# A lead of one quarter for the products over their sums, three sets of arrays, and a tower for each tile, in a one-core recommendation kernel

## The chip, the core and the metric

The kernel runs on one core of a Trainium2 chip, in one launch. The metric is the device time of that launch in microseconds; the median of three runs is quoted, and beside it one profiled run with its span (first to last recorded instruction). The engines are TensorE (PE in the rows, PEld its weight loads), VectorE (DVE), ScalarE (ACT), GpSimd (POOL) and SyncE (SP, which here only issues DMAs). All data are float32.

## The reference

For each of 2048 batches, 39 rows of 32 numbers are looked up in 39 tables (`e`, batch x 39 x 32). Two interaction layers follow, then a small network with weights 208x512, 512x256 and 256x1:

```python
def _cin_layer(h0, h, W):                      # W reshaped to (fields of h0, fields of h, K)
    return jnp.einsum('bid,bjd,ijk->bkd', h0, h, Wr)
conv1 = _cin_layer(x, x, W1)                   # K = 128
hidden1, final1 = conv1[:, :64, :], conv1[:, 64:, :]
conv2 = _cin_layer(x, hidden1, W2)             # K = 128
z = jnp.sum(jnp.concatenate([final1, conv2], axis=1), axis=2)
h = jnp.concatenate([z, dense_ctx], axis=1)    # 192 + 16
h = jnp.maximum(h @ W_top1 + b_top1, 0.0)
h = jnp.maximum(h @ W_top2 + b_top2, 0.0)
y = h @ W_top3
```

## The kernel before, in words

**Tiles and quarters.** The batch is cut into 16 tiles of 128 batches and each tile into 4 quarters of 32 batches; n = 0..63 numbers the quarters, q = n mod 4. All engines run their own program, in order, and meet at semaphores. (t, q) below is quarter q of tile t.

**Data in.** GpSimd gathers 39 table rows per batch by 39 indirect DMAs a tile (L236) into one of two buffers `x_rows`; the gather of tile t waits until VectorE has turned the x of tile t-2 into `hx` (`turn_x`, L250) and that tile has been stored. SP writes `x_rows` to DRAM with fields in front (`store_x`, 12 DMAs a tile, L198), then reads it back as five arrays of 39 or 117 partitions x 1024 (`load_arrays`, 14 DMAs of 156 KB a quarter, L207): an array is the fields at several shifts, so that products of two arrays give all pairs of fields. SP's program is one queue in order: loads of q = 0, 1, 2, the store of the next tile, loads of q = 3 (STORE_AHEAD = 3).

**Products and sums (hidden1).** A quarter has seven chunks c = 0..6. ScalarE copies three of the five arrays into PSUM one after the other (`hold`, two PSUM buffers, L303 by the helper), VectorE multiplies a held array by one in SBUF (`multiply`, L267), in place or into one of two `pairs` buffers, and TensorE sums each product over pairs with 8 matmuls of 32 columns of weights by 256 (`sum_products`, L435; the profile records each float32 matmul as two). Arrays and products sit in 2 sets, used by turns: the loads of quarter n wait for the sums of n-2, array by array (L205). VectorE then turns the sums of quarter n-1 into `hx` (`turn_hidden`, L275) right after product c = 2 of quarter n.

**Gram steps.** For each group of four batches, TensorE multiplies hidden1 and x with x (`gram`, 8 matmuls of 128x160 a quarter in blocks of 3, 3 and 2, L450), and ScalarE copies the results out with four copies a block (`take_gram`) into `gram_h` and `gram_x`. The Gram steps of quarter n-1 stand on TensorE behind the sums c = 4 and c = 6 of quarter n. They use two PSUM banks `aux_ps` by turns, together with the tower. ScalarE also spreads x into `x_diag` in even quarters (`spread_x`, four copies).

**The tower.** For each round of two tiles (256 batches) TensorE runs z_step (20 matmuls of 128x64 by 256, L460, and 20 of 128x128 by 256, L465), top1_step (8, L478 and L479), top2_step (8, L488) and y_step (2, L496) between the sums of the second quarter of the next tile, n mod 8 = 1; ScalarE copies the results out or applies the Relu.

**ScalarE's order in quarter n:** hold(n,2), half of spread_x (even q), hold(n+1,0), the tower's copies, take_gram(n-1,0), hold(n+1,1), take_gram(n-1,1), take_gram(n-1,2), the other half of spread_x. A hold waits for the array's load and for the last product that reads the PSUM buffer.

## Time and profile before

| what | us |
|---|---|
| median of three runs | 1028.51 (1017.48 to 1028.59) |
| profiled execution, time | 1033.49 |
| profiled execution, span | 1031.7 |
| TensorE busy | 812.0 |
| VectorE busy | 601.0 |
| ScalarE busy | 587.5 |
| GpSimd busy | 589.1 |

A busy share is an average over the whole span; the first matmul of the products starts 64 us into it. The mean granted TensorE clock is 0.93 of full speed. Times in the rows below are in microseconds from the span's start.

### The profile page before, as it was taken

Reading aid. Unit: us, or ns where it says so; the run is one execution under the profiler, and the core shown is the slowest. Engines: PE = TensorE matmul, PEld = TensorE weight load, DVE = VectorE, ACT = ScalarE, POOL = GpSimd, SP = SyncE. Lnnn points to the kernel's source line nnn. Section 1 sums busy time; section 2 is a strip of 40 time slices with the busy share of each in tenths; the row PEclk is TensorE's granted clock in tenths of the full one; section 3 lists DMA queues with packets and bytes.
Section 4 is the critical chain, followed back from the end, with each engine's and each line's share of the span. In section 5 each row is a group of like instructions: output and inputs, shape, how many; then the busy total and the mean of one; then the engine's idle time right before and its main releaser. Section 6 shows DMA issues by size and latency. Waiting matters only on the chain.

```text
span 1031.7 us, 22597 instructions
## 1 busy us (share of the span) xinstructions
PE 812.0 (79%) x9120; PEld 509.0 (49%) x9120; DVE 601.0 (58%) x539; ACT 587.5 (57%) x1170; POOL 589.1 (57%) x628
## 2 busy tenths in 40 slices
PE   0047386999869986899869986999878995899978
PEld 0013153575536654475536653475545653475556
DVE  2046285828665485828856475827866385827740
ACT  0015375737664775737755674837755584837771
POOL 6777777776757557573757557673767547200000
PEclk9998697999989997999989998999989998999999
DMA  4277888857887688857887678867888578856700
GB/s 143 42 177 150 180 218 196 215 128 193 176 220 172 160 192 189 219 118 189 167 232 175 157 187 180 231 134 174 180 216 182 146 190 178 232 123 167 201 12 1
DMA packets 192860, 173.90 MB, mean 169 GB/s; under 512 B 146482, under 2 KB 157348, under 8 KB 192628
## 3 DMA queue, kind: packets, MB, share of 16 engines
q1 hardware_dynamic: 172516, 162.05, 63.5%
q0 software_dynamic: 19968, 10.26, 6.5%
q8 instruction: 72, 1.18, 0.5%
q14 instruction: 32, 0.26, 0.1%
q10 hardware_dynamic: 272, 0.14, 0.1%
HBM read 157.14 MB, written 15.21 MB: 167 GB/s over the span
## 4 chain that ended last, share of the span: by engine, by line
PE 40%; ACT 20%; SPq 9%; issue 9%; DMA 8%; DVE 7%; POOL 7%; ACTq 0%; DVEq 0%; POOLq 0%
PE hidden_ps L435 15%; PE aux_ps L450 9%; DMA array<-x_fields 7%; POOL x_rows L236 7%; PE aux_ps L465 7%; ACT gram_x L303 6%; SPq L198 6%; ACT held_ps L303 5%; ACT gram_h L303 5%; DVE array L267 5%; PE aux_ps L460 4%; SPq L207 3%; ACT x_diag L303 3%; PE aux_ps L488 3%; PE aux_ps L478 2%
## 5 line engine op out<-in xcount | busy, mean ns | idle before, releaser
L236 POOL DMA_INDIRECT x_rows<-in_tbl,ids_sb x624 | 588.9, 944 | 295.9 <-issue 186.5
L267 DVE TENSOR_TENSOR array<-held_ps,array 117x1024 f32<-117x1024 f32 (+1 forms) x320 | 376.2, 1214 | 322.9 <-ACT held_ps L303 309.9
L435 PE MATMUL hidden_ps<-array,w_pair 117*32 117x256 f32 (+1 forms) x5120 | 354.1, 400 | 120.1 <-DVE array L267 117.8
L303 ACT ACTIVATE held_ps<-array 117x1024 f32<-117x1024 f32 x192 | 195.8, 1020 | 239.9 <-DMA array<-x_fields 201.4
L435 PEld LDWEIGHTS hidden_ps<-array,w_pair 117*32 117x32 f32 (+1 forms) x5120 | 153.2, 114 | 264.6 <-issue 101.1
L450 PE MATMUL aux_ps<-x_diag,hx 128*128 128x160 f32 x1024 | 192.5, 336 | 77.9 <-ACT gram_x L303 77.7
L450 PEld LDWEIGHTS aux_ps<-x_diag,hx 128*128 128x128 f32 x1024 | 159.1, 208 | 133.3 <-ACT gram_x L303 84.0
L303 ACT ACTIVATE gram_h<-aux_ps 64x240 f32<-64x240 f32 (+1 forms) x384 | 131.1, 341 | 79.3 <-PE aux_ps L450 73.6
L435 PE MATMUL hidden_ps<-pairs,w_pair 117*32 117x256 f32 x2048 | 150.0, 403 | 8.1 <-DVE pairs L267 7.6
L267 DVE TENSOR_TENSOR pairs<-held_ps,array 117x1024 f32<-117x1024 f32 x128 | 153.1, 1196 | 4.6 <-DMA array<-x_fields 4.3
L303 ACT ACTIVATE gram_x<-aux_ps 64x240 f32<-64x240 f32 (+1 forms) x384 | 132.4, 345 | 4.5
L303 ACT ACTIVATE x_diag<-hx 32x640 f32<-32x640 f32 x128 | 101.8, 795 | 2.1
L435 PEld LDWEIGHTS hidden_ps<-pairs,w_pair 117*32 117x32 f32 x2048 | 67.2, 116 | 68.7 <-DVE pairs L267 20.0
L465 PE MATMUL aux_ps<-gram_h,w_second 128*128 128x256 f32 x320 | 71.2, 382 | 0.0
L465 PEld LDWEIGHTS aux_ps<-gram_h,w_second 128*128 128x128 f32 x320 | 60.1, 190 | 10.9 <-issue 3.1
L250 DVE STREAM_TRANSPOSE hx<-x_rows 128x1248 f32<-128x1248 f32 x16 | 37.9, 2369 | 36.8 <-DMA x_rows<-in_tbl,ids_sb 36.8
L275 DVE STREAM_TRANSPOSE hx<-hidden_ps 128x512 f32<-128x512 f32 x64 | 45.0, 703 | 23.6 <-PE hidden_ps L435 23.6
L359 ACT ACTIVATE top<-aux_ps,bias 128x256 f32<-128x256 f32 x48 | 20.2, 471 | 47.9 <-PE aux_ps L479 33.3
L460 PE MATMUL aux_ps<-gram_x,w_final 128*64 128x256 f32 x320 | 37.8, 393 | 9.0 <-ACT gram_x L303 9.0
L303 ACT ACTIVATE z<-aux_ps 128x256 f32<-128x256 f32 x8 | 3.1, 384 | 61.5 <-PE aux_ps L465 61.5
L460 PEld LDWEIGHTS aux_ps<-gram_x,w_final 128*64 128x64 f32 x320 | 22.9, 141 | 23.9 <-ACT gram_x L303 12.6
L488 PE MATMUL aux_ps<-top,wt 128*128 128x256 f32 x128 | 29.8, 386 | 0.9 <-ACT top L359 0.9
(20 smaller groups left out, 117.0 us busy)
## 6 DMA issues: line engine op xcount, KB each, us to landing
array<-x_fields SPq DMA_DIRECT2D x896, 156.0 KB
x_rows<-in_tbl,ids_sb POOLq DMA_INDIRECT x624
x_fields<-x_rows SPq DMA_DIRECT2D x64, 104.0 KB
x_fields<-x_rows SPq DMA_DIRECT2D x64, 76.0 KB
x_fields<-x_rows SPq DMA_DIRECT2D x64, 52.0 KB
w_second<-in_w_pairs SPq DMA_DIRECT2D x1, 1280.0 KB
w_final<-in_w_final SPq DMA_DIRECT2D x1, 640.0 KB
wt<-in_w_top SPq DMA_DIRECT2D x1, 512.0 KB
```

The costliest lines, as they stand in the source:

```text
L198: sp.dma_start(to[:, row:row + n, :], rows[:, f:f + n, :]).then_inc(stored[t % 2][q], 16)
L207: sp.dma_start(pairs[n % 2][m][s * FIELDS:(s + 1) * FIELDS, :], x_fields[t][q, offset:offset + FIELDS, :])\
L236: pool.indirect_dma_start(out=x_rows[p][:, f * DIM:(f + 1) * DIM], out_offset=None, in_=tables[f], in_offset=bass.IndirectOffsetOnAxis(ap= ...
L250: nc.vector.transpose(hx[p][:, :, HID:HID + FIELDS].rearrange("p (q l) f -> p f l q", q=QUARTERS), x_rows[p][:].rearrange("p (f l q) -> p ...
L267: nc.vector.tensor_tensor(bufs[into][0:rows, :], factor[0:rows, :], bufs[sbuf_m][0:rows, :], ALU.mult).then_inc(products, 1)
L275: nc.vector.transpose(out, hidden_ps[n % 2][:].rearrange("p (h l d) -> p h l d", h=KHALVES, d=DIM))\
L303: return nc.scalar.activation(out, in_, ACT.Copy)
L435: last = nc.tensor.matmul(hidden_ps[n % 2][KTILE * g:KTILE * (g + 1), h * half:(h + 1) * half], w_pair[0:rows, c, h * KTILE:(h + 1) * KTIL ...
L450: last = nc.tensor.matmul(bank[:, k * GCOLS:(k + 1) * GCOLS], hx[t % 2][:, l0 + k, :], x_diag[:, l0 + k, :, :, :].rearrange("p a g f -> p ...
L460: last = nc.tensor.matmul(bank[HID * half:HID * (half + 1), 0:PAIR], w_final[:, f, :], gram_x[:, f, :], start=f < 2, stop=f >= HALF_F - 2)
L465: last = nc.tensor.matmul(bank[:, 0:PAIR], w_second[:, f, :], gram_h[:, f, :], start=f == 0, stop=f == HALF_F - 1)
L488: last = nc.tensor.matmul(out, wt2[:, m, k * 128:(k + 1) * 128], top1[:, m, :], start=m == 0, stop=m == M1 - 1)
```

## The change

Four edits that share one diff. The arrays and products get three sets instead of two, so the loads of quarter n wait for the sums of n-3. ScalarE's holds and VectorE's products run one quarter further ahead of TensorE (LEAD = 1): in the quarter in which TensorE sums n, they work on n+1 and begin n+2, and `turn_hidden(n-1)` stands behind product c = 3 of quarter n+1. The tower runs for each tile, on 128 batches instead of 256, in each quarter with q = 1 (n > 1); top1 uses one PSUM bank instead of two. The Gram steps of n-1 stand behind the sums c = 3 and c = 5 of quarter n instead of 4 and 6, and top2 behind c = 4.

```diff
 
-HIDDEN_TURN_AT = 2
-GRAM_AT = {4: (0, 1), 6: (2,)}
+SETS = 3
+LEAD = 1
+HIDDEN_TURN_AT = 3
+GRAM_AT = {3: (0, 1), 5: (2,)}
+TOP2_AT = 4
...
-def ends_round(n):
-
-    return n // (2 * QUARTERS) - 1 if n % (2 * QUARTERS) == 1 and n > 1 else None
+def ends_tile(n):
+
+    return n // QUARTERS - 1 if n % QUARTERS == 1 and n > 1 else None
...
     def tower(r, step):
-        order.extend({"z": [("z1", r), ("z2", r)], "top1": [("top1", r, 0), ("top1", r, 1)],
+        order.extend({"z": [("z1", r), ("z2", r)], "top1": [("top1", r)],
                       "top2": [("top2", r)], "y": [("y", r)]}[step])
...
-            if r is not None and c == 5:
+            if r is not None and c == TOP2_AT:
                 tower(r, "top2")
...
         pairs = [[sb(f"{'array' if m < ARRAYS else 'pairs'}{m}_{s}", [ROWS[0], QCOLS]) for m in range(BUFFERS)]
-                 for s in range(2)]
+                 for s in range(SETS)]
...
-        gram_h = sb("gram_h", [128, HALF_F, PAIR])
-        gram_x = sb("gram_x", [128, HALF_F, PAIR])
-        w_mirror = gram_h[0:ROWS[0], 0:2, :].rearrange("r a c -> r (a c)")[:, 0:CHUNKS * HID]\
+        gram_h = sb("gram_h", [128, HALF_F, TILE])
...
+        z1_ctx = sb("z1_ctx", [HID + CTX, TILE])
+        z1_odd = sb("z1_odd", [HID, TILE])
+        z2 = sb("z2", [128, TILE])
+        top1 = sb("top1", [128, M1, TILE])
+        top2 = sb("top2", [128, M2, TILE])
+        y_sb = sb("y_sb", [1, TILE])
...
-                    if n >= 2:
-                        sp.wait_ge(summed, CHUNKS * (n - 2) + CHUNK_INTO[m] + 1)
+                    if n >= SETS:
+                        sp.wait_ge(summed, CHUNKS * (n - SETS) + CHUNK_INTO[m] + 1)
...
-                if into >= ARRAYS and n >= 2:
-                    dve.wait_ge(summed, CHUNKS * (n - 2) + c + 1)
+                if into >= ARRAYS and n >= SETS:
+                    dve.wait_ge(summed, CHUNKS * (n - SETS) + c + 1)
...
-            for n in range(TOTAL):
+            for n in range(TOTAL + LEAD):
                 t, q = divmod(n, QUARTERS)
-                if q == 0:
-                    turn_x(t)
-                for c in range(CHUNKS):
-                    multiply(n, c)
-                    if c == HIDDEN_TURN_AT and n:
-                        turn_hidden(n - 1)
-                if ends_round(n) is not None:
-                    sum_z1(ends_round(n))
+                turned = n - 1 - LEAD
+                if n < TOTAL:
+                    if q == 0:
+                        turn_x(t)
+                    for c in range(CHUNKS):
+                        multiply(n, c)
+                        if c == HIDDEN_TURN_AT and turned >= 0:
+                            turn_hidden(turned)
+                else:
+                    turn_hidden(turned)
+                if n >= LEAD and ends_tile(n - LEAD) is not None:
+                    sum_z1(ends_tile(n - LEAD))
             turn_hidden(TOTAL - 1)
-            sum_z1(ROUNDS - 1)
+            sum_z1(TILES - 1)
...
-                col = (t % 2) * TILE + (q * QBLOCKS + l0) * GROUPS
+                col = (q * QBLOCKS + l0) * GROUPS
...
-            def relu(out, bank, m0, bias):
-                for k in range(2):
-                    last = nc.scalar.activation(out[:, m0 + k, :], bank[:, k * PAIR:(k + 1) * PAIR],
-                                                ACT.Relu, bias=bias[:, m0 + k:m0 + k + 1])
+            def relu(out, bank, bias, ms):
+                for m in range(ms):
+                    last = nc.scalar.activation(out[:, m, :], bank[:, m * TILE:(m + 1) * TILE],
+                                                ACT.Relu, bias=bias[:, m:m + 1])
                 last.then_inc(aux_copied, 1)
...
-            hold(0, 0)
-            hold(0, 1)
+            for n in range(LEAD):
+                for m in range(HELD):
+                    hold(n, m)
+            hold(LEAD, 0)
+            hold(LEAD, 1)
             for n in range(TOTAL):
                 t, q = divmod(n, QUARTERS)
-                r = ends_round(n)
-                more = n + 1 < TOTAL
-                hold(n, 2)
+                r = ends_tile(n)
+                ahead = n + LEAD
+                if ahead < TOTAL:
+                    hold(ahead, 2)
                 if q % 2 == 0:
                     spread_x(t, q // 2, (0, 1))
-                if more:
-                    hold(n + 1, 0)
                 if r is not None:
                     take_z(r)
                     take_top1(r)
                 if n:
                     take_gram(n - 1, 0)
-                if more:
-                    hold(n + 1, 1)
+                if ahead + 1 < TOTAL:
+                    hold(ahead + 1, 0)
                 if n:
                     take_gram(n - 1, 1)
+                if ahead + 1 < TOTAL:
+                    hold(ahead + 1, 1)
                 if r is not None:
...
-                for h in range(2):
-                    bank = aux_bank(("top1", r, h))
-                    for k in range(2):
-                        cols = slice((2 * h + k) * 128, (2 * h + k + 1) * 128)
-                        out = bank[:, k * PAIR:(k + 1) * PAIR]
-                        nc.tensor.matmul(out, wt1_z2[:, cols], z2[:], start=True, stop=False)
-                        last = nc.tensor.matmul(out, wt1_z1_ctx[:, cols], z1_ctx[:], start=False, stop=True)
-                    last.then_inc(aux_ready, 1)
+                bank = aux_bank(("top1", r))
+                for m in range(M1):
+                    cols = slice(m * 128, (m + 1) * 128)
+                    out = bank[:, m * TILE:(m + 1) * TILE]
+                    nc.tensor.matmul(out, wt1_z2[:, cols], z2[:], start=True, stop=False)
+                    last = nc.tensor.matmul(out, wt1_z1_ctx[:, cols], z1_ctx[:], start=False, stop=True)
+                last.then_inc(aux_ready, 1)
...
-                    if r is not None and c == 5:
+                    if r is not None and c == TOP2_AT:
                         top2_step(r)
```

The rows below are each engine's own program in order; names end in the number of their set or buffer, and the brackets name the semaphores that the row waits for. VectorE, before, all of quarter 25, with the transpose (L275) of the sums of quarter 24 behind its third product:

```order
L267 TENSOR_TENSOR array4_1<-held_ps1,array4_1 78x1024 [waits array4_1_loaded,factor_held]
L267 TENSOR_TENSOR pairs5_1<-held_ps1,array3_1 117x1024 [waits products_summed,array3_1_loaded]
L267 TENSOR_TENSOR array1_1<-held_ps1,array1_1 117x1024 [waits factor_held,array1_1_loaded]
L275 STREAM_TRANSPOSE hx0<-hidden_ps0 128x2x8x32 [waits products_summed]
L267 TENSOR_TENSOR pairs6_1<-held_ps0,array3_1 117x1024 [waits products_summed,array3_1_loaded,factor_held]
L267 TENSOR_TENSOR array2_1<-held_ps0,array2_1 117x1024 [waits factor_held,array2_1_loaded]
L267 TENSOR_TENSOR array0_1<-held_ps1,array0_1 117x1024 [waits factor_held]
L267 TENSOR_TENSOR array3_1<-held_ps1,array3_1 117x1024
```

And after, the same quarter 25, in the second of three sets (the transpose is now at L276 and turns the sums of quarter 23, which are in `hidden_ps1`):

```order
L268 TENSOR_TENSOR array4_1<-held_ps1,array4_1 78x1024 [waits array4_1_loaded,factor_held]
L268 TENSOR_TENSOR pairs5_1<-held_ps1,array3_1 117x1024 [waits products_summed,array3_1_loaded]
L268 TENSOR_TENSOR array1_1<-held_ps1,array1_1 117x1024 [waits factor_held,array1_1_loaded]
L268 TENSOR_TENSOR pairs6_1<-held_ps0,array3_1 117x1024 [waits products_summed,array3_1_loaded,factor_held]
L276 STREAM_TRANSPOSE hx1<-hidden_ps1 128x2x8x32 [waits products_summed]
L268 TENSOR_TENSOR array2_1<-held_ps0,array2_1 117x1024 [waits factor_held,array2_1_loaded]
L268 TENSOR_TENSOR array0_1<-held_ps1,array0_1 117x1024 [waits factor_held]
L268 TENSOR_TENSOR array3_1<-held_ps1,array3_1 117x1024
```

The transpose stands one product later, and it turns the sums of the quarter two before the products around it, where it was one before.

ScalarE, before, quarter 15 (odd q, no tower): three holds (`held_ps`) among the copies of the Gram results of `aux_ps`:

```order
L303 ACTIVATE held_ps1<-array2_1 117x1024 [waits products_ready,array2_1_loaded]
L303 ACTIVATE held_ps0<-array0_0 117x1024 [waits products_ready,array0_0_loaded]
L303 ACTIVATE gram_h<-aux_ps0 64x20x12 [waits aux_ready]
L303 ACTIVATE gram_h<-aux_ps0 64x20x12
L303 ACTIVATE gram_x<-aux_ps0 64x20x12 x2
L303 ACTIVATE held_ps1<-array1_0 117x1024 [waits products_ready,array1_0_loaded]
L303 ACTIVATE gram_h<-aux_ps1 64x20x12 [waits aux_ready]
L303 ACTIVATE gram_h<-aux_ps1 64x20x12
L303 ACTIVATE gram_x<-aux_ps1 64x20x12 x2
L303 ACTIVATE gram_h<-aux_ps0 64x20x8 [waits aux_ready]
L303 ACTIVATE gram_h<-aux_ps0 64x20x8
L303 ACTIVATE gram_x<-aux_ps0 64x20x8 x2
```

And after, quarter 15 again:

```order
L308 ACTIVATE held_ps0<-array2_1 117x1024 [waits products_ready,array2_1_loaded]
L308 ACTIVATE gram_h<-aux_ps1 64x20x12 [waits aux_ready]
L308 ACTIVATE gram_h<-aux_ps1 64x20x12
L308 ACTIVATE gram_x<-aux_ps1 64x20x12 x2
L308 ACTIVATE held_ps1<-array0_2 117x1024 [waits products_ready,array0_2_loaded]
L308 ACTIVATE gram_h<-aux_ps0 64x20x12 [waits aux_ready]
L308 ACTIVATE gram_h<-aux_ps0 64x20x12
L308 ACTIVATE gram_x<-aux_ps0 64x20x12 x2
L308 ACTIVATE held_ps0<-array1_2 117x1024 [waits products_ready,array1_2_loaded]
L308 ACTIVATE gram_h<-aux_ps1 64x20x8 [waits aux_ready]
L308 ACTIVATE gram_h<-aux_ps1 64x20x8
L308 ACTIVATE gram_x<-aux_ps1 64x20x8 x2
```

The hold of the next arrays (`array0`) moved from ahead of the first Gram copies to behind them, the hold of `array1` from behind the first to behind the second, and all three holds are for a quarter one further on.

TensorE, before, quarter 10 (no tower) from its fifth chunk on; L435 is a sum, L450 a Gram step:

```order
L435 MATMUL hidden_ps0<-array2_0,w_pair 32x256 [waits products_ready]
L435 MATMUL hidden_ps0<-array2_0,w_pair 32x256 x7
L450 MATMUL aux_ps1<-x_diag,hx0 128x160 [waits aux_copied,x_spread,hidden_turned]
L450 MATMUL aux_ps1<-x_diag,hx0 128x160 x2
L450 MATMUL aux_ps0<-x_diag,hx0 128x160 [waits aux_copied]
L450 MATMUL aux_ps0<-x_diag,hx0 128x160 x2
L435 MATMUL hidden_ps0<-array0_0,w_pair 32x256 [waits products_ready]
L435 MATMUL hidden_ps0<-array0_0,w_pair 32x256 x7
L435 MATMUL hidden_ps0<-array3_0,w_pair 32x256 [waits products_ready]
L435 MATMUL hidden_ps0<-array3_0,w_pair 32x256 x7
L450 MATMUL aux_ps1<-x_diag,hx0 128x160 [waits aux_copied]
L450 MATMUL aux_ps1<-x_diag,hx0 128x160
```

And after, quarter 10 from its fourth chunk on (the sum is now L443, a Gram step L458):

```order
L443 MATMUL hidden_ps0<-pairs6_1,w_pair 32x256 [waits products_ready]
L443 MATMUL hidden_ps0<-pairs6_1,w_pair 32x256 x7
L458 MATMUL aux_ps1<-x_diag,hx0 128x160 [waits aux_copied,x_spread,hidden_turned]
L458 MATMUL aux_ps1<-x_diag,hx0 128x160 x2
L458 MATMUL aux_ps0<-x_diag,hx0 128x160 [waits aux_copied]
L458 MATMUL aux_ps0<-x_diag,hx0 128x160 x2
L443 MATMUL hidden_ps0<-array2_1,w_pair 32x256 [waits products_ready]
L443 MATMUL hidden_ps0<-array2_1,w_pair 32x256 x7
L443 MATMUL hidden_ps0<-array0_1,w_pair 32x256 [waits products_ready]
L443 MATMUL hidden_ps0<-array0_1,w_pair 32x256 x7
L458 MATMUL aux_ps1<-x_diag,hx0 128x160 [waits aux_copied]
L458 MATMUL aux_ps1<-x_diag,hx0 128x160
```

The first two Gram blocks moved from behind the fifth sum to behind the fourth, and the third from behind the seventh to behind the sixth.

## Rows read from the trace of the kernel before

**Rows 1.** The page: span and busy time of each engine.

```profile
span 1031.7 us, 22597 instructions
...
PE 812.0 (79%) x9120; PEld 509.0 (49%) x9120; DVE 601.0 (58%) x539; ACT 587.5 (57%) x1170; POOL 589.1 (57%) x628
```

**Rows 2.** Waits, whole span: engine, line, releaser; us in total, times, longest.

```profile
DVE array L267 <- ACT held_ps L303: 309.9, 92, 16.7
ACT held_ps L303 <- DMA array<-x_fields: 201.4, 29, 57.8
...
PE aux_ps L450 <- ACT gram_x L303: 77.7, 11, 15.7
...
POOL x_rows L236 <- DVE hx L250: 106.9, 11, 17.5
```

**Rows 3.** PE in time order (start, length, line, shape, count, [idle before]): a quarter without tower.

```profile
487.36 1.07 PE L435 MATMUL hidden_ps<-array,w_pair 78*32 78x256 f32 x16
...
492.00 1.90 PE L450 MATMUL aux_ps<-x_diag,hx 128*128 128x160 f32 x12
...
496.44 1.07 PE L435 MATMUL hidden_ps<-array,w_pair 78*32 78x256 f32 x16
```

**Rows 4.** PE in time order: tower of the round of tiles 6 and 7.

```profile
552.27 4.54 PE L460 MATMUL aux_ps<-gram_x,w_final 128*64 128x256 f32 x40 [0.86 <-ACT gram_x L303]
556.74 8.90 PE L465 MATMUL aux_ps<-gram_h,w_second 128*128 128x256 f32 x40
...
567.43 0.70 PE L478 MATMUL aux_ps<-z,wt_z 128*128 128x256 f32 x2
...
571.10 1.07 PE L435 MATMUL hidden_ps<-pairs,w_pair 117*32 117x256 f32 x16
```

**Rows 5.** PE in time order: start of tile 1, start of tile 15, last sums.

```profile
134.51 1.07 PE L435 MATMUL hidden_ps<-array,w_pair 78*32 78x256 f32 x16
...
954.81 1.07 PE L435 MATMUL hidden_ps<-array,w_pair 78*32 78x256 f32 x16
...
996.99 1.99 PE L435 MATMUL hidden_ps<-array,w_pair 117*32 117x256 f32 x32
```

**Rows 6.** The page, part 5: busy us, mean ns of one, idle before and its releaser.

```profile
L303 ACT ACTIVATE held_ps<-array 117x1024 f32<-117x1024 f32 x192 | 195.8, 1020 | 239.9 <-DMA array<-x_fields 201.4
...
L303 ACT ACTIVATE gram_h<-aux_ps 64x240 f32<-64x240 f32 (+1 forms) x384 | 131.1, 341 | 79.3 <-PE aux_ps L450 73.6
...
L303 ACT ACTIVATE x_diag<-hx 32x640 f32<-32x640 f32 x128 | 101.8, 795 | 2.1
...
L250 DVE STREAM_TRANSPOSE hx<-x_rows 128x1248 f32<-128x1248 f32 x16 | 37.9, 2369 | 36.8 <-DMA x_rows<-in_tbl,ids_sb 36.8
L275 DVE STREAM_TRANSPOSE hx<-hidden_ps 128x512 f32<-128x512 f32 x64 | 45.0, 703 | 23.6 <-PE hidden_ps L435 23.6
```

**Rows 7.** DVE in time order: two products, one behind the other.

```profile
421.70 1.20 DVE L267 TENSOR_TENSOR array<-held_ps,array 78x1024 f32<-78x1024 f32 x1
422.83 1.20 DVE L267 TENSOR_TENSOR pairs<-held_ps,array 117x1024 f32<-117x1024 f32 x1
```

**Rows 8.** Stretches: start:end, length, busy us by engine, clock, DMA share, GB/s.

```profile
400.00:402.00 2.00, 0.39 (x8) 0.00 (x0) 0.00 (x0) 0.00 (x0) 1.51 (x2) 1.00 0.90 228
...
404.00:406.00 2.00, 0.00 (x0) 0.00 (x0) 0.00 (x0) 0.00 (x0) 1.39 (x3) 0.50 0.84 213
448.00:452.00 4.00, 4.00 (x43) 2.55 (x42) 0.00 (x0) 0.38 (x1) 2.85 (x4) 1.00 0.21 33
```

**Rows 9.** The page, part 3: the queue of SP: packets, MB, share of 16 engines.

```profile
q1 hardware_dynamic: 172516, 162.05, 63.5%
```

**Rows 10.** All engines in time order, tile 0: stores, a gather step, the first hold of quarter 3.

```profile
101.61 3.73 SPq L198 DMA_DIRECT2D x_fields<-x_rows  x4
101.66 0.94 POOL L236 DMA_INDIRECT x_rows<-in_tbl,ids_sb  x1 [0.30 <-issue]
...
118.61 1.03 ACT L303 ACTIVATE held_ps<-array 117x1024 f32<-117x1024 f32 x1 [17.58 <-DMA array<-x_fields]
```

81 lines of the change are left out of this document (37 added, 44 removed).

## Prediction, made before the changed kernel ran

> **What bounds the kernel now.** I read the busy times first [rows 1]: TensorE is the busiest with 812 of 1031.7 us, the others lie below 60%, so about a fifth of the span is TensorE's idle time and nobody is full. Who waits for whom [rows 2] gives a ring: TensorE waits for ScalarE's Gram copies (77.7 us), VectorE for ScalarE's holds (309.9 us), ScalarE for loads (201.4 us, of which 57.8 is the start). The loads in turn wait for TensorE's sums of two quarters before. GpSimd waits for VectorE (106.9 us), so the gathers are not the limit.
>
> In order of time, a quarter without tower or waits takes TensorE 496.44 - 487.36 = 9.1 us [rows 3]. The tower of a round takes 13.4 us for z (552.27 to 565.64), 3.7 for top1 (567.43 to 571.10), as much for top2 (as many matmuls of the same size) and 0.8 for y, 21.5 together, after a wait of 0.9 for the Gram copies [rows 4]. Two tiles without other waits would need 8 x 9.1 + 22.4 = 95.2 us, 47.6 a tile. The trace has (954.81 - 134.51) / 14 = 58.6 a tile [rows 5]. So 11 us a tile are the ring's. Outside it lie 134.5 us ahead of tile 1, 44.2 from the start of tile 15 to the last sum (998.98), and 32.7 behind it [rows 5]: 134.5 + 14 x 58.6 + 44.2 + 32.7 = 1031.8.
>
> **The change part by part.**
>
> *Third set.* A load of quarter m+3 may start while TensorE sums m. An array released last (sixth and seventh chunk, some 7 and 8 us into the quarter) is held or multiplied only after TensorE's fourth chunk of m+1 and a Gram copy, at 15 to 17 us. Before, it was wanted at about 10. From the first load issue to the first hold of a quarter before I read 12.5 us under full traffic (the four stores ahead of the loads are issued from 101.61 to 105.34, the ids and the first load behind them by about 106, hold at 118.61, [rows 10]), most of it the queue of 14 loads. That fits, with 1 to 3 us to spare. It removes most of ScalarE's wait for loads.
>
> *Transfers.* A quarter loads 14 x 39 rows x 4096 bytes = 2.24 MB. With the engines loaded the stretches show 213 to 228 GB/s at a share of 0.84 to 0.90 [rows 8], gathers included, so 10.2 us a quarter, 41 a tile; stores and gathers make the rest. The SP queue's 63.5% of the span [rows 9] and about 7% for the other queues are 727 us at full share, 45 a tile, 52 at a share of 0.87. This is as much as TensorE needs. A transfer stall in the tower shows as a share of 0.21 [rows 8]; three sets and a shorter tower fill most of that. The store of a tile now goes out in TensorE's q = 0 and the loads of q = 3 behind it, wanted only after the tower in q = 1, about 24 us later; 12 stores (0.93 us each to issue, [rows 10]) and 10.2 us of loads take 23. It fits, barely. I charge 0.5 us a tile.
>
> *Lead.* TensorE finds its products ready. What it can now wait for is `hidden_turned` at its fourth chunk. The loop is: Gram block 0.9 us (half of the 1.90 of [rows 3]), four copies at 0.36 = 1.45, hold 1.02, four products at 1.13, transpose 0.70 [rows 6, 7], in sum 8.6 us, and five handoffs of some 0.1. That is 9.1, just TensorE's own quarter, so it costs little. Behind the waiting Gram step stand three sums, and behind those the loads. Once a tile VectorE's transpose of x (2.37 us, [rows 6]) lies in this loop; it has 1.0 to spare, so 1.4 us. ScalarE has 3 holds and 12 copies in a quarter, 7.2 us, and with spread_x (3.2 us in even quarters) 10.4, then 7.2: 8.8 on average, under 9.1 only if the odd quarters make up for the even ones, which the order allows.
>
> *Tower a tile.* A z matmul record on 256 columns takes 8.90 / 40 = 0.22 us, a Gram record on 160 columns with the same 128 columns of weights 1.90 / 12 = 0.158 [rows 3, 4]. For 128 columns the bounds are 0.11 (half of 0.22) and 0.158. By the lower the tower takes 10.7 us, by the upper, for the 72 records with 128 columns of weights, 3.5 us more. I take 11.2, near the lower: 160/256 of 0.22 is 0.139, so the Gram record is nearly in proportion to its columns, and its 0.158 holds a change of bank. Plus the 0.9 wait in each tile. Since 2 x 11.2 replaces 21.5, the tower's own work grows by less than 1 us a round; ScalarE's tower copies double in number at about 0.3 each, 3 us a tile, inside the tower.
>
> The Trainium skill, "TensorE: Matmul & The Clock Gate", section "Part 3: Packing small matmuls", says that a weight load overlaps matmuls under way only when it goes to other rows of the array. By that rule a Gram record would cost its load and its stream in turn, the tower would not halve, and the sum would be that of the weight-bound rival below; the row of 0.158 against a load of 0.19 us each speaks against it.
>
> *A tile.* 4 x 9.1 + 11.2 + 0.9 + 1.4 + 0.5, and 0.6 for handoffs that are not covered, is 51.0 us.
>
> *Start.* The loads of quarter 3 still stand behind the store of tile 1, which waits for its gather (101.66); the first hold comes at 118.61 as before [rows 10]. TensorE now stops inside quarter 2, since its Gram step needs the transpose behind the fourth product of quarter 3: hold end 119.7, four products and the transpose, 125.4; the rest of quarter 2 with a half clock at first takes 7, quarter 3 takes 9.1: tile 1 starts at 141.5, 7 us later than before. *End:* from the last sum 32.7 us, of which the tower's 21 halve, less 1 us for Relus in series: 22.8. The last tile: 4 x 9.1 + 11.2 + 0.9 + 0.8 = 49.3.
>
> Sum: 141.5 + 14 x 51.0 + 49.3 + 22.8 = 927.6 us of span, against 1031.7. The profiled run lies 1.8 above its span and the median of three 5 below that run, so about 925.
>
> **Rivals.**
> 1. *Transfers become the limit.* For: 52 us a tile at a share of 0.87, and some idle is left in the tower. Against: stores and gathers push the share higher, and three sets buffer a quarter. At 54 us a tile the time is 927 + 42 - 2 = 967. Chance 0.18.
> 2. *GpSimd's pace is reached.* A gather step takes 0.94 + 0.30 us [rows 10], 39 make 48.6 a tile. If the handoffs, the transpose of x and the upper half of the tower's doubt cost nothing, the tile falls to this: 927 - 14 x 2.4 = 893. Chance 0.10.
> 3. *The loop of the lead is longer than TensorE's quarter*, slower or no gain. Place: the Gram step behind the fourth sum, waiting for the transpose that stands behind a hold that stands behind the last Gram copy. From 11.7 us a loop, a tile costs 4 x 11.7 + 11.2 = 58, what it costs now, and the 7 us of the start are lost; at 12.5, 1031 + 45 = 1070. For: all links lie in one chain now, where each lateness comes back next quarter. Against: its links sum to 8.6 from the rows. Chance 0.06, and 0.04 more for a part of it, ending near 1010.
> 4. *Weights bound the tower*: if 128 columns cost as much as 256, a tower for each tile takes 21.5: 925 + 16 x 10.3 = 1090. Against it stands the Gram row. Chance 0.03.
> 5. *The change does not do what it says*: the holds wait for loads as now and the lead is empty; then a tile stays at 58.6 less nothing, and the end's 10 us pay the start's 7: 1025. Chance 0.03.
> The forecast itself, 50 to 52.5 us a tile and 905 to 950, has 0.56.
>
> **How the numbers follow.** From 893 (rival 2) to 975 (rival 1 with 0.5 us more a tile) 0.84 is held; I leave it so. A measurement of this kernel tells 2% from no change (1008 and 1049). Faster: the forecast, rivals 1 and 2: 0.84, and part of rival 3, 0.03: 0.87. Within 2%: 0.06. Slower: 0.07.
>
> **What would show it.** In the profile after: z_step every 51 us or so, 6.7 us long; TensorE's busy time near 770 to 800; ScalarE's wait for loads outside the start below 60 us; VectorE's wait for holds halved or better; GpSimd's wait for the transpose of x near 30 us in place of 107; DMA share near 0.85 in most slices with no slice under 0.6; the first z_step a little after 150. Wrong would be: Gram steps waiting for `hidden_turned` 2 us or more in most quarters (rival 3), holds waiting for loads in most quarters (rival 1), z_step near 13 us (rival 4).

## The result, and the profile after

| what | before | after |
|---|---|---|
| median, us | 1027.03 (1017.48 to 1028.59, 4 runs) | 965.03 (960.74 to 966.07, 4 runs) |
| profiled execution: time / span | 1033.49 / 1031.7 | 960.74 / 958.9 |
| start of tile 1 | 134.5 | 141.4 |
| a tile, mean of tiles 1 to 14 | 58.6 | 53.2 |
| last tile, from its start to the last sum | 44.2 | 49.0 |
| behind the last sum | 32.7 | 24.0 |

The ratio is 0.9407, 95% interval 0.9341 to 0.9473: the change makes the kernel about 6% faster. The predicted 925 is 40 us too low; 965 lies in the whole range of 893 to 975, outside the 905 to 950 that the forecast itself had (0.56), and all but on the figure of rival 1 (967), transfers as the limit. The closeness to 967 is in part luck: rival 1 had 54 us a tile and a median 2 us under its span, measured were 53.2 and a median 6 us above the span. Below, a run more than 1.5% above the fastest of its kernel counts as slow and is left out of the ratio but not of the median, which concerns one run each of "both", "no stores" and "stores between".

First the page of the changed kernel, as in [rows 1], with the slices of clock and DMA and SP's queue:

```profile
span 958.9 us, 24603 instructions
...
PE 788.9 (82%) x10048; PEld 552.6 (58%) x10048; DVE 605.2 (63%) x547; ACT 600.3 (63%) x1250; POOL 589.5 (61%) x628
...
PEclk9997788999999999999999999999999899999999
DMA  4368688888888888888888887888888888878400
...
q1 hardware_dynamic: 172516, 162.05, 68.7%
```

TensorE is busy 23 us less than before, at a mean granted clock of 0.96 in place of 0.93, and still idles for 170 us. Between the start and the last three slices no DMA slice falls under 0.7, and SP's queue (bytes unchanged from [rows 9]) now has 68.7% of the span: the transfers are almost everywhere near the share at which [rows 8] showed them loaded.

The waits from 130 us on, that is without the start (engine, line, releaser; us in total, times, longest):

```profile
DVE array L268 <- ACT held_ps L308: 220.1, 105, 11.9
...
POOL x_rows L237 <- DVE hx L251: 44.2, 9, 8.1
ACT held_ps L308 <- DMA array<-x_fields: 43.3, 36, 4.2
...
PE aux_ps L458 <- DVE hx L276: 34.0, 31, 4.4
PE aux_ps L468 <- ACT gram_x L308: 33.1, 16, 3.3
```

And the same view of the kernel **before**:

```profile
DVE array L267 <- ACT held_ps L303: 279.1, 85, 16.2
...
ACT held_ps L303 <- DMA array<-x_fields: 108.2, 24, 11.5
...
PE aux_ps L450 <- ACT gram_x L303: 60.5, 8, 9.6
```

ScalarE's wait for loads fell from 108.2 to 43.3 us, but it comes 36 times in some 60 quarters, in small pieces. VectorE's wait for holds fell by a fifth only. TensorE's Gram steps wait 34.0 us for `hidden_turned`, 2.3 a tile, where before they waited 60.5 us for copies, in 8 waits only. GpSimd's wait fell from 106.9 [rows 2] to 44.2.

TensorE in time order (start, length, line, operation, shape, count) gives the time of a tile. Each row holds the last sums of a tile and the first of the next, whose part begins 0.9 behind the row's start. So tile 1 starts at 141.4 and tile 15 at 885.9, 14 x 53.2 us apart; [rows 5] has the same places before:

```profile
140.53 1.94 PE L443 MATMUL hidden_ps<-array,w_pair 117*32 117x256 f32 x32
...
884.97 1.94 PE L443 MATMUL hidden_ps<-array,w_pair 117*32 117x256 f32 x32
```

The same view around two towers: z's first step of one; then of another both steps of z, the first record pair of top1 and the sums on either side of it:

```profile
265.54 4.07 PE L468 MATMUL aux_ps<-gram_x,w_final 128*64 128x128 f32 x40 [2.34 <-ACT gram_x L308]
...
424.17 2.40 PE L468 MATMUL aux_ps<-gram_x,w_final 128*64 128x128 f32 x40 [2.44 <-ACT gram_x L308]
426.50 4.73 PE L473 MATMUL aux_ps<-gram_h,w_second 128*128 128x128 f32 x40
431.17 1.07 PE L443 MATMUL hidden_ps<-pairs,w_pair 117*32 117x256 f32 x16
...
433.03 0.49 PE L485 MATMUL aux_ps<-z,wt_z 128*128 128x128 f32 x2
...
435.01 1.07 PE L443 MATMUL hidden_ps<-pairs,w_pair 117*32 117x256 f32 x16
```

At full clock z takes 2.33 + 4.67 us, or 0.117 a record on 128 columns; top1 takes 435.01 - 433.03 = 1.98, top2 has as many matmuls, and y 0.33 in the same view. The tower is 11.3 us against 21.5 for two tiles before [rows 4]. The first row has 4.07 us for the 40 records that take 2.40 elsewhere: it stands behind a 2.34 us wait, and the clock was at its half level (1.2 of 2.4 GHz) in part of it (granted 0.50 from 266 to 268 us). The length of the wait alone does not decide this: waits of 2.44 (the second row) and 2.66 us were followed by the full clock. The wait ahead of z was 33.1 / 16 = 2.1 us on average.

Stretches (start:end, length, busy us of PE, PEld, DVE, ACT, POOL, clock, DMA share, GB/s): the steady part, a stretch with a store in it, the stretch behind it, and below them the page's sizes of packets:

```profile
194.00:886.00 692.00, 634.40 (x8232) 447.07 (x8235) 491.67 (x447) 490.22 (x1025) 444.64 (x472) 0.98 0.85 202
420.00:429.00 9.00, 6.56 (x94) 5.44 (x87) 7.43 (x7) 7.16 (x15) 6.83 (x8) 1.00 0.76 113
429.00:462.00 33.00, 30.65 (x398) 21.34 (x400) 20.15 (x19) 20.96 (x46) 21.07 (x23) 1.00 0.86 212
...
DMA packets 193140, 174.02 MB, mean 181 GB/s; under 512 B 146618, under 2 KB 157620, under 8 KB 192900
```

While stores and gathers run, the share is 0.76 and only 113 GB/s move in this stretch, which was chosen where the stores show most (from 412 to 427, the time in which SP issues them, 173 GB/s move at 0.85, probably since loads issued earlier are still under way); the loads behind them move 212. A mean over all (202) hides it. SP's queue around the store of tile 7, and the next ScalarE hold that waited for a load:

```profile
412.03 14.54 SPq L199 DMA_DIRECT2D x_fields<-x_rows  x12
426.61 0.62 SPq L189 DMA_DIRECT2D ids_sb<-in_ids  x1
427.33 22.18 SPq L208 DMA_DIRECT2D array<-x_fields  x33
...
440.85 1.03 ACT L308 ACTIVATE held_ps<-array 117x1024 f32<-117x1024 f32 x1 [2.23 <-DMA array<-x_fields]
```

The 12 stores hold SP's queue for 14.5 us, the loads follow. And here is what the same place looked like in the kernel **before**, in a tile that had no tower behind its store (SP, ScalarE and TensorE in time order):

```profile
380.03 13.60 SPq L198 DMA_DIRECT2D x_fields<-x_rows  x12
...
406.95 1.03 ACT L303 ACTIVATE held_ps<-array 117x1024 f32<-117x1024 f32 x1 [11.03 <-DMA array<-x_fields]
...
409.55 1.44 PE L450 MATMUL aux_ps<-x_diag,hx 128*128 128x160 f32 x4 [9.16 <-ACT gram_x L303]
```

The store takes 13.6 us, the hold behind it waits 11.0 for its load, and the Gram copies queued behind that hold keep TensorE waiting 9.2 us. Before, every second tile had a tower (13 us of z) to cover this and every second one had none. Now each tile has one. TensorE's rows before have seven such stops of 6.7 to 9.6 us between 130 and 960 us, one in each second tile, each behind a store without a tower; they sum to 60.1 us, 4.3 a tile. That this cover is where the gain comes from is read from these rows; the store's place was not moved by itself in the kernel before.

SP waits too: between 200 and 880 us it stands 179.1 us, in 116 waits of at most 4.7, until TensorE's sums release an array that it is to load into. So a load can be late because its array came free late, and not only because the transfers are slow; a fourth set was not tried.

### The profile page after: what moved, and what is told of

It is laid out like the page before. It is cut to its first block, busy times and chain, and to the rows that moved or that the text cites. A ratio compares the mean times of both kernels' runs of the same rounds, so it can differ in the third digit from the quotient of the medians.

```text
span 958.9 us, 24603 instructions
## 1 busy us (share of the span) xinstructions
PE 788.9 (82%) x10048; PEld 552.6 (58%) x10048; DVE 605.2 (63%) x547; ACT 600.3 (63%) x1250; POOL 589.5 (61%) x628
## 2 busy tenths in 40 slices
DMA packets 193140, 174.02 MB, mean 181 GB/s; under 512 B 146618, under 2 KB 157620, under 8 KB 192900
## 3 DMA queue, kind: packets, MB, share of 16 engines
q1 hardware_dynamic: 172516, 162.05, 68.7%
## 4 chain that ended last, share of the span: by engine, by line
PE 42%; DMA 19%; SPq 12%; DVE 8%; ACT 8%; issue 7%; POOL 4%; ACTq 0%; DVEq 0%
DMA array<-x_fields 19%; PE hidden_ps L443 17%; PE aux_ps L458 9%; SPq L208 6%; PE aux_ps L473 6%; SPq L199 6%; PE aux_ps L468 4%; POOL x_rows L237 4%; DVE array L268 3%; DVE pairs L268 3%; PE aux_ps L495 2%; ACT held_ps L308 2%; ACT gram_h L308 2%; ACT gram_x L308 2%; PE aux_ps L485 1%
## 5 line engine op out<-in xcount | busy, mean ns | idle before, releaser
L443 PE MATMUL hidden_ps<-array,w_pair 117*32 117x256 f32 (+1 forms) x5120 | 331.6, 387 | 71.1 <-DVE array L268 71.1
L308 ACT ACTIVATE held_ps<-array 117x1024 f32<-117x1024 f32 x192 | 195.9, 1021 | 153.2 <-DMA array<-x_fields 136.4
L443 PEld LDWEIGHTS hidden_ps<-array,w_pair 117*32 117x32 f32 (+1 forms) x5120 | 156.9, 111 | 180.5 <-issue 88.0
L458 PE MATMUL aux_ps<-x_diag,hx 128*128 128x160 f32 x1024 | 178.0, 318 | 60.5 <-DVE hx L276 57.8
L458 PEld LDWEIGHTS aux_ps<-x_diag,hx 128*128 128x128 f32 x1024 | 146.6, 194 | 115.5 <-DVE hx L276 73.7
L443 PE MATMUL hidden_ps<-pairs,w_pair 117*32 117x256 f32 x2048 | 142.9, 387 | 0.9 <-DVE pairs L268 0.9
L443 PEld LDWEIGHTS hidden_ps<-pairs,w_pair 117*32 117x32 f32 x2048 | 68.9, 111 | 44.2 <-DVE pairs L268 2.9
L468 PE MATMUL aux_ps<-gram_x,w_final 128*64 128x128 f32 x640 | 50.7, 328 | 33.1 <-ACT gram_x L308 33.1
L473 PE MATMUL aux_ps<-gram_h,w_second 128*128 128x128 f32 x640 | 77.4, 281 | 0.0
L473 PEld LDWEIGHTS aux_ps<-gram_h,w_second 128*128 128x128 f32 x640 | 74.3, 195 | 3.4 <-issue 3.4
L468 PEld LDWEIGHTS aux_ps<-gram_x,w_final 128*64 128x64 f32 x640 | 46.1, 169 | 40.6 <-ACT gram_x L308 40.6
L364 ACT ACTIVATE top<-aux_ps,bias 128x128 f32<-128x128 f32 x96 | 28.3, 368 | 58.4 <-PE aux_ps L486 55.9
L276 DVE STREAM_TRANSPOSE hx<-hidden_ps 128x512 f32<-128x512 f32 x64 | 45.0, 703 | 11.8 <-PE hidden_ps L443 11.8
L495 PEld LDWEIGHTS aux_ps<-top,wt 128*128 128x128 f32 x256 | 29.8, 191 | 7.6 <-ACT gram_x L308 4.9
```

Source lines behind the costliest of these rows:

```text
L276: nc.vector.transpose(out, hidden_ps[n % 2][:].rearrange("p (h l d) -> p h l d", h=KHALVES, d=DIM))\
L308: return nc.scalar.activation(out, in_, ACT.Copy)
L443: last = nc.tensor.matmul(hidden_ps[n % 2][KTILE * g:KTILE * (g + 1), h * half:(h + 1) * half], w_pair[0:rows, c, h * KTILE:(h + 1) * KTIL ...
L458: last = nc.tensor.matmul(bank[:, k * GCOLS:(k + 1) * GCOLS], hx[t % 2][:, l0 + k, :], x_diag[:, l0 + k, :, :, :].rearrange("p a g f -> p ...
L468: last = nc.tensor.matmul(bank[HID * half:HID * (half + 1), 0:TILE], w_final[:, f, :], gram_x[:, f, :], start=f < 2, stop=f >= HALF_F - 2)
L473: last = nc.tensor.matmul(bank[:, 0:TILE], w_second[:, f, :], gram_h[:, f, :], start=f == 0, stop=f == HALF_F - 1)
```

## The experiments

All ratios are to the kernel before on the same chip as the run, with its 95% interval; "a tile" is (start of tile 15 - start of tile 1) / 14 in the profiled run. The theories are A (order and handoffs among the engines cost the extra 2.2 us a tile) and B (the transfers do), and later what each part of the change is worth.

**Half the load bytes.**

```diff
+LOADED = 512
...
-sp.dma_start(pairs[n % SETS][m][s * FIELDS:(s + 1) * FIELDS, :],
-             x_fields[t][q, offset:offset + FIELDS, :])\
+sp.dma_start(pairs[n % SETS][m][s * FIELDS:(s + 1) * FIELDS, 0:LOADED if n >= SETS else QCOLS],
+             x_fields[t][q, offset:offset + FIELDS, 0:LOADED if n >= SETS else QCOLS])\
```

> The changed kernel, but from quarter 3 on each array load moves 512 of its 1024 columns (it leaves out half of the data; everything else is issued as before), so a quarter's 14 loads carry 1.12 MB in place of 2.24. Theory A (the order of the work sets the tile: VectorE's transpose of x and ScalarE's holds stand ahead of the Gram copies and transposes that TensorE waits for, and late loads only make it worse): loads are no longer late, ScalarE's wait for loads outside the start goes from 78 us to under 10, but the wait for the Gram copies ahead of each tower (2.1 us) and the one for hidden_turned (2.8 us a tile) keep about 3 us a tile; a tile falls from 53.2 to about 51, the time from 965 to about 935. Theory B (transfers set the tile): a tile falls to the sum of TensorE's own work, 36.4 + 11.3 = 47.7, or to GpSimd's 48.6, the time to about 900.

It leaves half of the data out, from quarter 3 on. 904.30 us, ratio 0.8791 (0.8733 to 0.8849); tile 1 at 136.4, a tile 49.5. The waits of z and of the Gram steps from 130 us on, and the steady stretch (columns as in the stretches above):

```profile
PE aux_ps L469 <- ACT gram_x L309: 17.5, 16, 2.0
PE aux_ps L459 <- DVE hx L277: 13.8, 29, 0.8
...
186.00:829.00 643.00, 617.55 (x8156) 433.64 (x8152) 483.08 (x442) 483.82 (x1014) 450.69 (x478) 1.00 0.53 125
```

From 130 us on no hold waits for a load, at a share of 0.53, and every one of the 14 intervals from z to z within the kernel's loop is 49.5 us, where those of the changed kernel lie between 49.5 and 55.2. With prompt loads the tile costs 49.5, below the predicted 51.0: the engines' order allows what was forecast and 1.5 us more, and the loads cost 53.2 - 49.5 = 3.7 us a tile, where the sum had 0.5. The wait rows show how the lateness reaches TensorE: z waits 17.5 us for 33.1, the Gram steps 13.8 for 34.0. These 36 us and the steps of z at half clock (some 1.5 us in each second tower, none within the loop here) are most of the 14 x 3.7 = 52. The measured 904 lies between theory A's 935 and theory B's 900, next to B's.

**Three edits of order.** ScalarE copies the Gram results ahead of its holds in q = 0 and 1 (`act_order`); VectorE turns x behind the fourth product instead of at the quarter's start (`turn_x_later`); and both.

```diff
+holds_late = n > 1 and q in (0, 1)
 if n:
     take_gram(n - 1, 0)
+if holds_late:
+    take_gram(n - 1, 1)
+if holds_late and q == 0:
+    take_gram(n - 1, 2)
 if ahead + 1 < TOTAL:
     hold(ahead + 1, 0)
-if n:
+if n and not holds_late:
     take_gram(n - 1, 1)
...
-if n:
+if n and not (holds_late and q == 0):
     take_gram(n - 1, 2)
```

```diff
-if q == 0:
-    turn_x(t)
 for c in range(CHUNKS):
     multiply(n, c)
     if c == HIDDEN_TURN_AT and turned >= 0:
         turn_hidden(turned)
+    if c == HIDDEN_TURN_AT and q == 0:
+        turn_x(t)
```

> The changed kernel with another order on ScalarE in the quarters with q = 0 and q = 1: all Gram copies of q = 0 ahead of the two holds, and in q = 1 the second block's copies ahead of the first hold. No instruction is added or removed. Theory A: z_step's wait falls from 2.1 us to under 0.5 and the Gram wait inside the tower (1.6) goes, 2 to 3 us a tile, the time falls from 965 to 925 to 935. Theory B: the transfers take what is given, the tile stays above 52.5, ScalarE waits longer for loads, and the time is within 8 us of 965.

> The changed kernel with VectorE's transpose of x moved from ahead of the first product of a tile to behind the transpose of hidden sums that follows its fourth product. Theory A: the wait for hidden_turned in the quarter before a tile, about 1.4 us, goes: 14 to 20 us less, about 948. The gathers are released about 5 us later, of which GpSimd has 2.8 us a tile to spare, so a part of that could come back. Theory B: within 6 us of 965.

> Both moves of the two runs before together. Theory A: the gains add, 4 us a tile, about 910. Theory B: at most 10 us below 965, and the DMA share stays where it is (0.88 in nearly every slice).

| | median | ratio | a tile |
|---|---|---|---|
| copies first | 954.19 | 0.9280 (0.9200 to 0.9360) | 52.8 |
| x turned later | 958.53 | 0.9330 (0.9254 to 0.9407) | 52.9 |
| both | 962.90 | 0.9291 (0.9190 to 0.9391) | 53.5 |

With the copies first, z in TensorE's order and the two waits read:

```profile
419.45 2.40 PE L473 MATMUL aux_ps<-gram_x,w_final 128*64 128x128 f32 x40
...
ACT held_ps L308 <- DMA array<-x_fields: 46.5, 32, 2.6
PE aux_ps L463 <- DVE hx L276: 44.0, 27, 2.9
```

The wait ahead of z is gone (no bracket), as the edit means, and 10 us more wait for the transpose stand in its place, and 9.9 us in which top2 waits for the Relus of top1; the wait for loads stays (46.5 against 43.3). The three intervals overlap each other and that of the changed kernel. Theory A's places are real waits, but by the medians freeing them yields 2 to 11 us, and not in sum: they were not what set the pace. The 954 of the first edit falls between the two theories' figures (925 to 935, and within 8 us of 965).

**No stores after tile 1.**

```diff
-for q in range(QUARTERS):
+for q in range(QUARTERS if t < 2 else 0):       # in store_x
...
-    x_fields[t][q, offset:offset + FIELDS, :]
+    x_fields[t % 2][q, offset:offset + FIELDS, :]
```

> The changed kernel without the 12 stores of each tile from tile 2 on; the array loads of tile t then read what tile t mod 2 stored (it leaves out the stores, so the products of later tiles are those of the first two). Loads are unchanged in number and size. Theory B1 (the 12 to 15 us in which SP issues a tile's stores, with loads standing behind them, are what the tile pays): a tile falls from 53.2 to 49.5, the pace of the half loads, about 910. Theory B2 (the bytes of the loads themselves are the limit): 4 x 10.1 us of loads leave room below 49.5 too, so B2 would show only if the loads run slower than 10.1 us a quarter; then it ends above 930.

943.60 us, ratio 0.9131 (0.9046 to 0.9216), a tile 51.5. A stretch in the tower and the one behind it:

```profile
421.00:433.00 12.00, 12.00 (x131) 9.50 (x130) 0.46 (x1) 4.25 (x12) 8.95 (x11) 1.00 0.34 84
433.00:454.00 21.00, 20.52 (x287) 13.48 (x286) 19.18 (x18) 18.24 (x38) 13.10 (x15) 1.00 0.83 214
```

The stores are worth 1.7 us a tile, not the whole 3.7; the 910 that was expected if they were all of it did not come. In z's two steps TensorE sums nothing, so no array is released: SP waits for TensorE up to 13.6 us at a time, which means that all three sets are full, and the share drops to 0.34; behind it the loads run at 0.83. A quarter's 2.24 MB at the 214 GB/s of the second row are 10.4 us, more than the 9.1 of TensorE's quarter. By this estimate TensorE outruns the loads outside the tower, and the three sets do not hold enough for the quarters between towers.

**Stores laid between loads.** From tile 1 on, SP issues one store of the next tile ahead of the first load of q = 3 and one behind each load, until the 12 are out; the same with both edits of order.

```diff
-if q == STORE_AHEAD and t + 1 < TILES:
-    store_x(t + 1)
+if q == STORE_AHEAD and 0 < t < TILES - 1:
+    stores = store_steps(t + 1)
+    next(stores)
+    load_arrays(t, q, stores)
+    for _ in stores:
+        pass
     if t + 3 < TILES:
         load_ids(t + 3)
+    continue
+if q == STORE_AHEAD and t == 0:
+    store_x(t + 1)
+    load_ids(t + 3)
 load_arrays(t, q)
```

`store_steps` is `store_x` as a generator that issues one DMA a step, and `load_arrays` takes a step of it behind each load.

> The changed kernel, from tile 1 on with each of the 12 stores issued between two of the 14 loads of quarter q = 3 in place of all 12 ahead of them; same transfers, same bytes. Theory B1: the stores' issue time is filled with loads, the 20.7 us from the first store to the last load of q = 3 shrink to 17 or so, a tile to 50 to 51, about 930. If instead the total work of the DMA engines (45.9 us a tile at full share, 52.2 at 0.88) is what counts, a tile stays above 52 and the time above 950.

> The interleaved stores together with ScalarE's other order in q = 0 and 1 and the later transpose of x. B1: the order's gains of 2 to 3 us a tile can now show, down to 49 us a tile, about 905. If the DMA engines' total work counts: within 10 us of the interleaved stores alone.

935.93 us, ratio 0.9070 (0.9003 to 0.9136), a tile 51.4; and 930.02, 0.9020 (0.8967 to 0.9073), a tile 51.0. The first one's steady stretch and wait for loads:

```profile
197.00:861.00 664.00, 625.99 (x8166) 440.72 (x8162) 484.02 (x443) 484.99 (x1014) 443.74 (x470) 0.99 0.86 209
...
ACT held_ps L322 <- DMA array<-x_fields: 17.9, 15, 2.5
```

The bytes are the same as in the changed kernel, the rate rises from 202 to 209 GB/s, ScalarE waits 17.9 us for loads instead of 43.3, and 29 us go (the intervals are apart). This costs nothing but an order on SP, and it gives at least as much as leaving the stores out. An order on SP alone does this, with the engines' own orders untouched, so this half of the loss lay with the transfers (B): a block of slow stores ahead of loads. The other half, from 51.4 to 49.5, stays. Both edits of order on top bring 6 us by the medians (the intervals overlap), and do not reach the 905 of the expectation's first branch: its second, that the total work of the transfers counts, is the one that came.

**What each part is worth.** The changed kernel without its lead (`LEAD = 0`, and the places of transposes, Gram steps and holds of before); that with two sets, which leaves the tower for each tile; that without lead with half the load bytes; and without lead with the stores between the loads.

```diff
-LEAD = 1
-HIDDEN_TURN_AT = 3
-GRAM_AT = {3: (0, 1), 5: (2,)}
-TOP2_AT = 4
+LEAD = 0
+HIDDEN_TURN_AT = 2
+GRAM_AT = {4: (0, 1), 6: (2,)}
+TOP2_AT = 5
...
+if ahead + 1 < TOTAL:
+    hold(ahead + 1, 0)
 if r is not None:
     take_z(r)
...
     take_gram(n - 1, 0)
 if ahead + 1 < TOTAL:
-    hold(ahead + 1, 0)
+    hold(ahead + 1, 1)
 if n:
     take_gram(n - 1, 1)
-if ahead + 1 < TOTAL:
-    hold(ahead + 1, 1)
```

```diff
-SETS = 3
+SETS = 2
```

> The changed kernel with LEAD = 0 and the order of before (ScalarE's holds, the transpose behind the third product, Gram steps behind the fifth and seventh sums, top2 behind the sixth); three sets and the tower for each tile stay. If the lead is what lets TensorE run through, a tile is back near 57 and the time near 1015; if three sets alone keep the loads flowing, the time is within 15 us of 965, since the transfers set it.

> Two sets, no lead, the order of before, and only the tower for each tile (with its one bank for top1) taken from the change: the run without the lead, but with two sets in place of three. If the third set is what the change gains by (TensorE's releases come a quarter earlier, so the loads run on through the tower), this is near the kernel before, 1010 to 1030 us; if halving and spreading the tower does it, it is near 961, the run without the lead.

> The run without the lead, with the loads cut to 512 of 1024 columns from quarter 3 on (half of the data is left out), against the same cut with the lead (904). If the lead is worthless because the transfers set the tile, it shows its worth here, where they don't: TensorE waits for products once a quarter again, about 2 us a tile or more, 930 to 960. If it is worthless in itself: within 10 us of 904.

> The run without the lead, with the interleaved stores (936 with the lead). If the transfers still set the tile with interleaved stores, within 8 us of 936; if they don't, the lead shows and this is 945 to 960.

| tower a tile, and | median | ratio | tile 1 starts | a tile |
|---|---|---|---|---|
| two sets, no lead | 971.94 | 0.9439 (0.9378 to 0.9499) | 133.6 | 54.2 |
| three sets, no lead | 961.22 | 0.9305 (0.9252 to 0.9359) | 133.5 | 54.1 |
| three sets, lead (the change) | 965.03 | 0.9407 (0.9341 to 0.9473) | 141.4 | 53.2 |
| three sets, no lead, half the bytes | 953.48 | 0.9266 (0.9218 to 0.9315) | 128.7 | 53.4 |
| three sets, lead, half the bytes | 904.30 | 0.8791 (0.8733 to 0.8849) | 136.4 | 49.5 |
| three sets, no lead, stores between | 958.42 | 0.9312 (0.9264 to 0.9360) | 132.8 | 53.4 |
| three sets, lead, stores between | 935.93 | 0.9070 (0.9003 to 0.9136) | 141.7 | 51.4 |

The waits from 130 us on, in this order: two sets (with its steady stretch), three sets, half the bytes, stores between:

```profile
190.00:890.00 700.00, 642.73 (x8116) 439.67 (x8108) 478.96 (x439) 482.61 (x1005) 447.40 (x475) 0.97 0.84 196
...
ACT held_ps L308 <- DMA array<-x_fields: 72.2, 42, 3.6
...
PE hidden_ps L443 <- DVE array L268: 42.0, 37, 2.6
...
PE aux_ps L458 <- ACT gram_x L308: 3.1, 4, 1.7
```

```profile
PE hidden_ps L443 <- DVE array L268: 42.7, 38, 2.5
...
ACT held_ps L308 <- DMA array<-x_fields: 30.0, 12, 3.7
```

```profile
PE hidden_ps L444 <- DVE array L269: 42.1, 36, 2.3
```

```profile
PE hidden_ps L457 <- DVE array L282: 41.5, 36, 2.3
...
ACT held_ps L322 <- DMA array<-x_fields: 1.8, 1, 1.8
```

- The tower for each tile alone gives 0.944, nearly all of the change's gain. Of TensorE's 60.5 us of waits for Gram copies before, 3.1 are left, none over 1.7 us: the stops of each second tile are gone, and their 4.3 us a tile are about what a tile fell by (4.4, from 58.6 to 54.2). The steady stretch moves 196 GB/s at a share of 0.84; from [rows 5], the same bytes went in 58.6 us a tile before.
- The third set takes 42 of 72 us off the wait for loads and some 10 us off the median (the two intervals are just apart, 0.9378 and 0.9359; in the profiled runs a tile is all but the same, 54.2 and 54.1, and the spans differ by 4.6). The lead, in the change as it is, gives nothing that these runs can tell.
- Without the lead TensorE waits 42 us for arrays, and that row is the same with two sets, with half the bytes and with stores between the loads. From the fifth tower to the one before the last, three kernels without lead (full bytes, half, stores between) take 53.1 to 53.6 us from each z to the next, though their loads differ widely: there the ring of engines sets the pace, at 53.2. The DMA share would not have told it: without the lead and with the stores between it is 0.86 in the steady stretch from 190 to 850 us, as with the lead, though ScalarE waits only 1.8 us for loads.
- With the lead the ring's own pace is 49.5, and the loads' 53.2 takes over. The two limits lay side by side. So the lead shows nothing alone, and is worth 49 us once the loads are prompt and 22 us once the stores are spread.

The third set and the lead without the smaller tower were not tried. By the shapes in the kernels a third set takes seven arrays of 4 KB more in each partition, 28 KB, and the tower's arrays for 128 batches in place of 256 give 25 KB back; whether the set would find room without that is not shown.

**The best version.** Stores between loads, both edits of order, and in tile 0 the loads of quarter 3 ahead of the store of tile 1, so that the lead costs less at the start (the edit is against the run before it with both orders).

```diff
+load_arrays(t, q)
 if q == STORE_AHEAD and t == 0:
     store_x(t + 1)
     load_ids(t + 3)
-load_arrays(t, q)
```

> Interleaved stores, ScalarE's other order and the later transpose of x (930), and in tile 0 the loads of q = 3 ahead of the store of tile 1, which waits for its gather. TensorE no longer stops inside quarter 2 for that gather; tile 1 should start near 131 in place of 140. The gathers of tiles 2 and 3 then hold it back a little; I expect 4 to 9 us less, 921 to 926. If the transfers' total work takes it back, 930.

921.67 us (918.50 to 922.74), ratio 0.8941 (0.8892 to 0.8990): faster than both kernels. Start of tile 1 and of tile 15 on TensorE, and ScalarE's wait for loads:

```profile
134.67 1.94 PE L462 MATMUL hidden_ps<-array,w_pair 117*32 117x256 f32 x32
...
845.86 1.94 PE L462 MATMUL hidden_ps<-array,w_pair 117*32 117x256 f32 x32
...
ACT held_ps L322 <- DMA array<-x_fields: 19.1, 13, 2.8
```

Tile 1 starts at 135.6, six us earlier than in the changed kernel (131 was expected), and a tile takes 50.8.

## Why the prediction was right or wrong

Against its own sum, 927.6 of span where 958.9 was measured:

- **Start:** 141.5 predicted, 141.4 measured. The reading that TensorE would stop inside quarter 2 for its Gram step held (it stands 15.6 us, until 124.1, for the transpose), and with the loads ahead of the store (the best version) it starts at 135.6.
- **Last tile and tail:** 49.3 and 22.8 predicted, 49.0 and 24.0 measured.
- **Tower:** 11.2 us predicted, 11.3 at full clock. A record on 128 columns costs 0.117, near the lower bound of 0.11 that was chosen. The Trainium skill's rule ("TensorE: Matmul & The Clock Gate", "Part 3: Packing small matmuls") that a weight load overlaps matmuls under way only when it goes to other rows does not hold here (the same section also lets a load run ahead into a background weight buffer, which this would fit). The weight loads of z's second step, by form (busy us, mean ns, idle before), all use all rows:

```profile
L473 PEld LDWEIGHTS aux_ps<-gram_h,w_second 128*128 128x128 f32 x640 | 74.3, 195 | 3.4 <-issue 3.4
```

  At 0.195 us for a load and 0.117 for a record with all that it needs, loads overlap matmuls and each other. Rival 4 is out.
- **z wait:** 0.9 was read from one quarter before, 2.1 was measured, and behind it z's first step was at half clock for a part in 8 of the 16 towers. The Gram steps' wait for the transpose, 2.3 us a tile, stands where turn_x (1.4) and handoffs (0.6) were charged; with prompt loads it is 0.9. With prompt loads the tile still came to 49.5, so the sum of all these terms but the transfers' (50.5) was 1.0 too high, not too low.
- **Transfers, the step that failed:** "It fits, barely. I charge 0.5 us a tile." The run with half the bytes puts the term at 3.7. The step had the issue of 12 stores at 0.93 us (11 us); in the changed kernel the 14 blocks took 12.9 to 18.4. It had all bytes at 213 to 228 GB/s, where a stretch with stores moved 113. The premise that the tower's idle share is filled by three sets was half right: the sets are full by then, and the run without stores shows 0.34 in the tower. The better figure stood in the same paragraph, 52 us a tile at a share of 0.87, above the forecast of 51.0. Done again with the page after: all queues together need 76.6% of 958.9 us, over 16 tiles 45.9 at full share, and 54.0 at the measured 0.85, next to the measured 53.2. It is no floor for these bytes, though: with another order on SP and the engines a tile took 51.0 and 50.8.
- **Why it made the median 40 us too low:** 14 x 2.2 = 31 us from this, 1.2 from the tail, and 9.3 because the median of three runs before lay 5 below the profiled run, which was used, where after it lies 4.3 above. That offset is scatter between runs of one kernel, not a property to forecast with.
- **Lead:** rival 3, a loop longer than TensorE's quarter, did not come: with half the bytes a tile is 49.5. The lead's worth was not in the prediction as a term of its own. It held that the ring's 11 us a tile go by sets and lead together; the runs show that the tower for each tile removes 58.6 - 54.2 = 4.4 of them, in a way the prediction did not see, and the rows put it down to each store having a tower to stand behind: the seven stops of 6.7 to 9.6 us are not there with the tower for each tile. It took the alternation of tiles with and without a tower as a mean of 58.6 and lost sight of the 9.2 us stop in every second one.
- **GpSimd's pace** (rival 2, 48.6 a tile) was not reached in any run: with half the bytes GpSimd never waited for VectorE, and a tile still took 49.5.
- **Signs:** z every 53 us and not 51, 7.0 us long at full clock for 6.7; TensorE busy 788.9, as forecast; load waits 43 us from 130 us on, under the 60 named, and yet the transfers were the limit, so this sign was set too high (with prompt loads it is nothing); waits for holds not halved; GpSimd 44 for 30; DMA share near 0.85 and no slice under 0.6 between the start and the last three, as forecast; first z at 159. "Holds waiting for loads in most quarters", named as the sign of rival 1, is what came, or nearly: 36 waits in some 60 quarters, none over 4.2 us.

## What to carry to other kernels

When two limits lie close together (here engines without the lead and transfers, both near 53 us a tile), an edit that lifts one shows almost nothing; lift the other in a trial kernel (half the bytes, for example) before dropping it. Where transfers come in kinds with different rates, work out the period from each kind's own stretch, not from a mean share, and count which work covers the slow kind in every period, not in every second one. Small stores laid between large loads cost less than the same stores in one block ahead of them where the loads are the limit (936 for 965 us here); where the engines were (without the lead) it made no difference clear of noise (958 for 961).

## What the runs showed of the hardware

- The same bytes through the same queue moved at 202 GB/s at a share of 0.85 with 12 stores in a block and at 209 at 0.86 with each store between two loads, in the steady stretches of the changed kernel and of that with stores laid between, some 2% more for each busy DMA engine. Without the lead the same pair has 202 at 0.85 and 204 at 0.86, so the 2% are not shown to come from the order.
- In the changed kernel 146,618 of 193,140 packets are under 512 bytes, and the stretch with stores moves 113 GB/s at a share of 0.76, where loads and gathers move 212 at 0.86. The run without stores has 39,994 such packets, so the other 106,624 are the stores'. The Trainium skill ("DMA: Bandwidth & Descriptors", "Specifications") asks for 512 bytes or more for full rate; this trace agrees.
- A float32 matmul record with 128 columns took 0.117 us, with 256 columns 0.22 [rows 4]: time in proportion to columns, though the weight load of each is longer than that by its own record (0.195).
